# Causal attention on Trainium2: output of the first batch moved to the last group, bias by GpSimd, row transfer, a growing lead

## The chip, the cores and the metric

The kernel runs on one core of one Trainium2 chip. The metric is device time in microseconds (us) of one execution. The program is a chain of eight layers (four attentions, four feed-forward layers); the change lies in the seventh, the causal attention of layer L3, and in two small places that prepare its output bias.

Engines are named as the profile names them: PE is TensorE's matmul, PEld its weight load, DVE is VectorE, ACT is ScalarE, POOL is GpSimd, SP is SyncE, which issues the transfers (DMAs) here. SBUF is the on-chip working memory of 128 partitions; PSUM holds matmul results in eight banks of 128 x 512 fp32.

## The reference

```python
def _L3_attn_ref(x, Wq, bq, Wk, bk, Wv, bv, Wp, bp):      # 16 heads of 8
    q, k, v = (heads(Wq, bq), heads(Wk, bk), heads(Wv, bv))
    q = _apply_rope(q, cos, sin)
    k = _apply_rope(k, cos, sin)
    att = jnp.einsum('bhqd,bhkd->bhqk', q, k) * (1.0 / np.sqrt(D))
    att = jnp.where(causal[None, None], att, NEG_BIG)
    att = jax.nn.softmax(att, axis=-1)
    y = jnp.einsum('bhqk,bhkd->bhqd', att, v)
    y = y.transpose(0, 2, 1, 3).reshape(B, T, C)
    return jnp.einsum('btc,oc->bto', y, Wp) + bp

x = x + _L3_attn_ref(_layernorm(x, axis=-1), L3_attn_Wq, ..., L3_attn_Wp, L3_attn_bp)
x = x + _L3_ffn_ref(_layernorm(x, axis=-1), ...)
```

Here x is 2 batches x 1024 tokens x 128 features, in fp32. The residual x stays in SBUF through all layers, as `c.x` (128 partitions, 16 tiles of 128 tokens, 128 features).

## The kernel before

The softmax needs each query's largest score before the exponential. The kernel computes the scores twice. The *first scores* have queries on the partitions, so DVE can take the row maximum along the free dimension (L1896). The *second scores* have keys on the partitions, which is the layout that the product with the values needs; there the maximum is subtracted by three extra rows of the query operand, the *rows of tops*: the maximum split into three bf16 parts, against rows of -1 in the key operand.

The 32 (batch, head) pairs are handled in `QUADS` = 8 groups of four heads; groups 0 to 3 are batch 0, groups 4 to 7 batch 1. A group has

- 24 first-score units (`first` on PE at L1739 and L1744, `maxima` on DVE at L1896). A unit is up to 128 queries x 512 keys for two heads; PE writes it into one of two PSUM buffers and DVE reads it from there. After the 24th unit of a group DVE combines and splits the maxima (L1899, L772 to L780).
- one turn of the tops (`turn_tops`, 16 transposes, L1753) into one of the same two PSUM buffers, and two DVE copies of three partitions each from there into the query operand `q_stack` (`copy_rows`, L1907).
- 20 steps of second scores (`second`, L1772 and L1777, into a ring of three banks), each with two exponentials on ACT (L1865), and the products with the values (`attend`, L1790).
- two `norm` items: ACT copies the accumulated values out of PSUM (L1872), PE transposes them (L1799), DVE divides by the softmax's sum (L1915, L1920).

After a batch's four groups its output is made in two halves: `turn` (transpose of the attention's result, L1807, copied to SBUF at L1925) and `project` (L1817: product with the output weights; L1818: a one-row product that adds the output bias), and `add` (L1931) adds the result to the residual.

Each engine runs its own instruction list, in the order in which the Python program writes it; engines meet only at semaphores. The order is written by hand: within a group, step `x` of 0 to 19 issues second scores, then the first-score units that `per_step[x]` gives, then, at fixed steps, tops (`rows_at` = 13), values (`attend_at`), norms (`norm_at`), output items (`turn_at`, `project_at`). The units of group n's steps belong to the *next* groups: the lead is `ahead` = 11 units beyond the next group's 24. Before the first step a prologue runs 24 + 11 = 35 units with no second scores, and the tops of group 0 after the 26th of them.

All first-score units, tops, norms and output items are *items* of one list that alternates between the two PSUM buffers. PE may claim item i when DVE has taken item i - 2 (semaphore `taken`); for the item two places behind the tops PE also waits for the second of the two row copies (`second_rows`). `second(n, 0)`, the first step of group n, waits for group n's rows. Batch 0's output items stand in group 4, at steps 8 to 11; batch 1's come at the end, after the last norm. The next layer starts when the block of this one has ended on all engines.

SP's list in this block stores the last rotated queries and keys to DRAM and loads them back as stacked rows for batch 1; GpSimd has no work in the block. The exponential's table is loaded on ACT by the first exponential.

Of the kernel before, what the change touches and what calls it, by code (L numbers as in the profile page):

```python
# [13 lines left out]
P = 128  # L14
# [1584 lines left out]
def causal_attention(nc, c, q_stack, k_stack, v, raw, w_out, b_out, stacked, parts, pending):  # L1599
# [14 lines left out]
    ahead = 11  # L1614
    per_step = [1, 1, 1, 2, 1, 1, 1, 2, 1, 1, 1, 2, 0, 0, 1, 2, 2, 1, 2, 1]
# [4 lines left out]
    rows_at, norm_at, turn_at, project_at = 13, (12, 26), (8, 10, 12, 14), (9, 11, 13, 15)  # L1620
    with ExitStack() as ctx:
# [13 lines left out]
        o, ot = c.xn, c.xt  # L1635
        first_ps = [c.ps[:, 2 * k:2 * k + 2, :] for k in range(2)]
# [6 lines left out]
        inverted = sem("inverted")  # L1643
# [15 lines left out]
        def units_of_step(n, x):  # L1659

            m = (n + 1) * per_quad + ahead
            lo, hi = sum(per_step[:x]), sum(per_step[:x + 1])
            return [u for u in range(m + lo, m + hi) if u < QUADS * per_quad]

        def tops_of_step(n, x):
            return x == rows_at and n + 1 < QUADS
# [9 lines left out]
        def out_items(n, x):  # L1676

            if n != quads_per_batch:
                return []
# [5 lines left out]
        def positions():  # L1685

            where, count = {}, 0
            for n in range(-1, QUADS):
                for x in range(steps):
                    if n < 0 and x:  # L1690
                        continue
                    for u in range(per_quad + ahead) if n < 0 else units_of_step(n, x):
# [16 lines left out]
        tops_at = {i: item[1] for item, i in at_item.items() if item[0] == "tops"}  # L1709

        @block.sync
        def _(sp):
# [4 lines left out]
            load_rows(sp, scratch, (q_stack, k_stack), written, stacked, 1)  # L1717

        @block.tensor
        def _(pe):  # L1720
            def claim(*item):

                i = at_item[item]
                if i >= 2:
                    pe.wait_ge(taken, i - 1)
                    if i - 2 in tops_at:
                        pe.wait_ge(second_rows, tops_at[i - 2] + 1)
# [29 lines left out]
            def second(n, x):  # L1757
                iq, jj, p = second_steps[x]
                gp = 2 * n + p
                if x == 0:  # L1760
                    pe.wait_ge(taken, at_item["tops", n] + 1)
                    pe.wait_ge(second_rows, n + 1)
# [47 lines left out]
            def project(b, g):  # L1810
# [3 lines left out]
                for j in range(TPC):  # L1814
                    t = b * TPB + g * TPC + j
                    part = out[:, 0, j * P:(j + 1) * P]
                    pe.matmul(part, ot[:, t * P:(t + 1) * P], w_out[:, :], start=True, stop=False)  # L1817
                    mm = pe.matmul(part, c.ones_row[:, :], b_out[:, :], start=False, stop=True)  # L1818
# [9 lines left out]
            for u in range(per_quad + ahead):  # L1828
# [26 lines left out]
        def _(act):  # L1855
# [17 lines left out]

            act.wait_ge(setup, 4)
# [7 lines left out]
            copy_u(QUADS - 1, 1)  # L1882

        @block.vector
        def _(dve):
# [18 lines left out]
            def copy_rows(n):  # L1904
                src = serve("tops", n)
                for h in range(2):
                    dve.tensor_copy(q_stack[top_rows(h), 2 * n:2 * n + 2, :],  # L1907
                                    src[top_rows(h), :, :].bitcast(BF16)).then_inc(taken if h == 0 else second_rows, 1)
# [13 lines left out]
            def copy_turned(b, g):  # L1922
                src = serve("turn", b, g)
                at = b * SEQ + g * BANK
# [1045 lines left out]
```

## Time and profile before

| | us |
|---|---|
| median of 3 runs | 2154.8 (2152.25 to 2159.75) |
| the profiled execution, its own time | 2152.91 |
| its span (first to last instruction) | 2151.1 |
| busy in the span: PE | 1741.6 |
| busy: DVE | 1443.6 |
| busy: ACT | 1034.5 |
| busy: POOL | 162.3 |
| mean granted TensorE clock | 0.894 |

The span is the profiled execution from its first to its last instruction; the 1.8 us around it belong to its time. Busy times are unions over an engine's instructions and do not add up across engines. The granted clock is 1.00 at the upper level (2.4 GHz) and 0.50 at the lower (1.2 GHz). The causal attention's block runs from about 1641 to 1948 us of the span.

### The profile page before, as it was taken

How to read it: one execution, taken by the hardware profiler on the slowest of the kernel's cores; microseconds unless marked ns; L12 is line 12 of the kernel's file. 1: busy time of each engine (PE TensorE's matmuls, PEld its weight loads, DVE VectorE, ACT ScalarE, POOL GpSimd, SP SyncE). 2: the span in 40 equal slices, each digit the busy share in tenths (PEclk: the TensorE clock that was granted, in tenths of full speed). 3: DMA queues.
4: the chain of work that ended last, by engine and by line, in shares of the span. 5: the costliest groups of instructions: out<-in, count | busy, mean ns of one | idle time of the engine just before them, and what ended most of it. 6: DMA issues, size and time to landing. Idle time of an engine off the chain costs nothing. (4 is left out here: it accounts for less than half of the span.)

```text
span 2151.1 us, 43345 instructions
## 1 busy us (share of the span) xinstructions
PE 1741.6 (81%) x17443; PEld 992.5 (46%) x17443; DVE 1443.6 (67%) x2804; ACT 1034.5 (48%) x1918; POOL 162.3 (8%) x143
## 2 busy tenths in 40 slices
PE   4535689999997499974689999999685788886998
PEld 2414344444443366652245545555452444444665
DVE  5788556656663677787987788760348888734666
ACT  4223256646664222231487788788220566572221
POOL 0000002101212200031000000000222000000000
PEclk9767889999998599976799999999786799996999
DMA  1000000000000000028000000000108100000001
GB/s 39 1 0 0 29 1 1 1 1 1 1 1 1 8 16 21 18 85 177 1 2 2 2 2 2 2 2 3 37 28 197 21 2 2 2 2 8 22 18 31
DMA packets 32101, 42.60 MB, mean 20 GB/s; under 512 B 3876, under 2 KB 23608, under 8 KB 31800
## 3 DMA queue, kind: packets, MB, share of 16 engines
q1 hardware_dynamic: 31928, 40.13, 7.5%
q8 instruction: 129, 2.11, 0.4%
q14 instruction: 44, 0.36, 0.1%
HBM read 26.49 MB, written 13.63 MB: 19 GB/s over the span
## 5 line engine op out<-in xcount | busy, mean ns | idle before, releaser
L2562 DVE TENSOR_REDUCE blm_tops<-psum 128x16 f32<-128x1024 f32 x256 | 301.6, 1220 | 50.9 <-PE psum L2328 50.2
L2482 ACT ACTIVATE blm_e<-psum 128x512 f32<-128x512 f32 x512 | 271.1, 603 | 34.7 <-PE psum L2358 34.0
L982 ACT ACTIVATE wide_e<-psum,wide_minus_top 128x1024 f32<-128x1024 f32 x128 | 143.2, 1119 | 135.2 <-DVE wide_minus_top L1070 135.2
L1865 ACT ACTIVATE cau_e<-psum 128x512 f32<-128x512 f32 (+1 forms) x320 | 160.5, 555 | 85.4 <-PE psum L1772 61.7
L1896 DVE TENSOR_REDUCE cau_tops<-psum 128x2 f32<-128x1024 f32 (+1 forms) x192 | 174.0, 953 | 22.8 <-PE psum L1744 11.6
L1070 DVE TENSOR_REDUCE wide_minus_top<-psum 128x1 f32<-128x1024 f32 x128 | 150.8, 1220 | 54.8 <-PE psum L886 54.8
L439 DVE SCALAR_TENSOR_TENSOR x_res<-psum,moe_comb,x_res 128x128 f32<-128x128 f32 x528 | 148.6, 345 | 37.1 <-PE psum L382 35.9
L886 PE MATMUL psum<-wide_kt,wide_qt 64*128 64x512 f32 x512 | 153.7, 658 | 23.8 <-ACT wide_e L982 13.2
L382 PEld LDWEIGHTS psum<-moe_w,moe_prod 128*128 128x128 f32 x1056 | 138.6, 192 | 62.4 <-issue 62.1
L1075 DVE COPY wide_et<-psum 128x512 f32<-128x512 f32 x128 | 88.5, 692 | 91.8 <-PE psum L902 88.4
L392 PE MATMUL psum<-x_norm_t,moe_w 128*128 128x512 f32 x264 | 138.1, 606 | 9.5 <-DMA moe_w<-in_l3f_weights_dram 8.7
L2328 PE MATMUL psum<-blk_k_stack,blk_q_stack 64*128 64x512 bf16 x512 | 105.9, 420 | 47.6 <-DVE blm_tops L2562 30.3
L382 PE MATMUL psum<-moe_w,moe_prod 128*128 128x128 f32 x1056 | 139.4, 275 | 0.0
L2368 PE MATMUL psum<-blm_e,blk_v 128*32 128x256 f32 x2048 | 137.3, 385 | 0.3 <-ACT blm_e L2482 0.3
L2353 PE MATMUL psum<-blk_q_stack,blk_k_stack 64*128 64x256 bf16 x1024 | 129.2, 275 | 9.7 <-ACT blk_ut L2503 3.9
L394 PE MATMUL psum<-x_norm_t,moe_w 128*128 128x512 f32 x264 | 136.7, 600 | 0.0
L2358 PE MATMUL psum<-blk_mask_t,blk_hot 64*128 64x256 bf16 x1024 | 127.4, 270 | 0.0
L918 PE MATMUL psum<-wide_et,wide_v 128*64 128x512 f32 x512 | 126.0, 616 | 0.8 <-ACT wide_outs L997 0.8
L902 PEld LDWEIGHTS psum<-identity,wide_e 64*128 64x128 f32 x2048 | 84.7, 141 | 79.8 <-issue 78.8
L414 ACT ACTIVATE moe_gated<-psum,moe_w 128x512 f32<-128x512 f32 x68 | 46.7, 687 | 135.5 <-PE psum L392 135.5
L1739 PE MATMUL psum<-rot_k_stack,rot_q_stack 64*128 64x512 bf16 (+3 forms) x384 | 68.8, 365 | 39.6 <-DVE cau_tops L1896 18.7
L414 ACT ACTIVATE moe_gated<-psum 128x512 f32<-128x512 f32 x64 | 38.2, 597 | 130.2 <-PE psum L392 130.2
(349 smaller groups left out, 2909.2 us busy)
## 6 DMA issues: line engine op xcount, KB each, us to landing
moe_w<-in_l1f_weights_dram SPq DMA_DIRECT2D x17, 193.5 KB, 2.3
rows_blk<-blk_ut SPq DMA_DIRECT2D x8, 384.0 KB, 5.0
rows_rot<-rot_parts SPq DMA_DIRECT2D x8, 384.0 KB, 4.7
moe_w<-in_l3f_weights_dram SPq DMA_DIRECT2D x16, 192.0 KB, 2.3
rows_blk<-blk_ut SPq DMA_DIRECT2D x8, 256.0 KB, 4.9
blk_q_stack<-rows_blk SPq DMA_DIRECT2D x8, 256.0 KB, 9.3
blk_k_stack<-rows_blk SPq DMA_DIRECT2D x8, 256.0 KB, 11.9
rows_rot<-rot_parts SPq DMA_DIRECT2D x8, 256.0 KB, 4.9
```

The lines of the kernel that those rows point to most:

```text
L382: mm = pe.matmul(y_ps[g % 2][:, j * P:(j + 1) * P], prod[g % 2][:, j * P:(j + 1) * P], w[k][:, 2 * P:3 * P], start=True, stop=True)
L392: pe.matmul(a_ps[g % 2], w[k][:, 0:P], x, start=True, stop=True).then_inc(a_ready, 1)
L394: pe.matmul(b_ps[g % 2], w[k][:, P:2 * P], x, start=True, stop=True).then_inc(b_ready, 1)
L439: op = dve.scalar_tensor_tensor(c.x[:, t, :], y_ps[g % 2][:, j * P:(j + 1) * P], comb[:, t, e:e + 1] if isinstance(e, int) else comb[:, t, ...
L886: mm = pe.matmul(score_bank(T, h, half), qt[rows, hp, t * P:(t + 1) * P], kt[rows, hp, half * BANK:(half + 1) * BANK], start=True, stop=True)
L982: act.activation(e[h][:, :, :], score_ps(T, h), ACT.Exp, bias=minus_top[:, T, h:h + 1], accum_out=l[:, T, h:h + 1]).then_inc(exp_ready, 1)
L1070: dve.tensor_reduce(minus_top[:, T, h:h + 1], score_ps(T, h), AX.XY, ALU.max, negate=True).then_inc(top_ready, 1)
L1865: act.activation(out[:, 0:width], second_ps[(unit + h) % 3][:, 0:width], ACT.Exp, scale=SCALE).then_inc(exp_done, 1)
L1896: dve.tensor_reduce(tops[:, lo // BANK, p, t, :], src[:, :, 0:hi - lo], AX.X, ALU.max).then_inc(taken, 1)
L2368: mm = pe.matmul(av_ps[32 * j:32 * j + 32, h * 2 * P:(h + 1) * 2 * P], v_window(n, 2 * p + h, 4 * half + j), e[(16 * n + part) % 3][:, h, ...
L2482: act.activation(out, shared("exp", n, x, h), ACT.Exp, scale=SCALE).then_inc(exp_done, 1)
L2562: dve.tensor_reduce(tops[:, 2 * p:2 * p + 2, t, lo // BLK:(lo + BANK) // BLK], src.rearrange("p h (b j) -> p h b j", j=BLK), AX.X, ALU.max ...
```

## The change

1. **Output of batch 0** moves from group 4 to group 7, the last one, which has no first scores: `turn` at steps 4 and 8, `project` at steps 6 and 10.
2. **Output bias**: the one-row products (L1818) go. GpSimd adds the bias, now loaded as 128 equal rows, to all of `c.x` with one instruction, once DVE has taken the first item; `add` waits for it.
3. **Rows of tops**: DVE copies the whole turned tile (128 partitions) once, into `staged`, and SP sends the three rows of each half into `q_stack` by two DMAs per group. The claim of an item no longer waits for rows; `second(n, 0)` waits for both DMAs.
4. **Lead**: the prologue runs 24 + 3 = 27 units. The steps of groups 0 to 3 hold 26 units each instead of 24, so that the lead is 3, 5, 7, 9 and from group 4 on 11, as before. Each of these groups has its own list of units by step, and the next group's tops are turned at step 16, 15, 14 and 13.
5. ACT runs one exponential of one column ahead of its first wait.

```diff
-    ahead = 11
-    per_step = [1, 1, 1, 2, 1, 1, 1, 2, 1, 1, 1, 2, 0, 0, 1, 2, 2, 1, 2, 1]
+    paces = [[2, 1, 2, 1, 2, 1, 2, 1, 2, 1, 2, 1, 2, 1, 0, 0, 0, 1, 2, 2],
+             [1, 2, 1, 2, 1, 2, 1, 2, 1, 2, 1, 2, 1, 0, 0, 0, 1, 2, 2, 2],
+             [1, 1, 2, 1, 2, 1, 1, 2, 1, 2, 1, 2, 0, 0, 0, 1, 2, 2, 2, 2],
+             [1, 1, 1, 2, 1, 1, 1, 2, 1, 1, 1, 2, 0, 0, 2, 2, 2, 2, 2, 1],
+             [1, 1, 1, 2, 1, 1, 1, 2, 1, 1, 1, 2, 0, 0, 1, 2, 2, 1, 2, 1]]
+    aheads = [3]
+    for n in range(QUADS):
+        aheads.append(aheads[n] + sum(paces[min(n, len(paces) - 1)]) - per_quad)
-    rows_at, norm_at, turn_at, project_at = 13, (12, 26), (8, 10, 12, 14), (9, 11, 13, 15)
+    rows_at, norm_at, turn_at, project_at = (16, 15, 14, 13), (12, 26), (4, 8), (6, 10)
+        staged = c.xt[:, SEQ:2 * SEQ].bitcast(BF16).rearrange("p (a i) -> p a i", a=2)
 def units_of_step(n, x):
-            m = (n + 1) * per_quad + ahead
+            pace = paces[min(n, len(paces) - 1)]
+            m = (n + 1) * per_quad + aheads[n]
 def tops_of_step(n, x):
-            return x == rows_at and n + 1 < QUADS
+            return n + 1 < QUADS and x == rows_at[min(n, len(rows_at) - 1)]
 def out_items(n, x):
-            if n != quads_per_batch:
+            if n != QUADS - 1:
 # SP
+            for n in range(QUADS):
+                sp.wait_ge(taken, at_item["tops", n] + 1)
+                for h in range(2):
+                    sp.dma_start(out=q_stack[top_rows(h), 2 * n:2 * n + 2, :], in_=staged[top_rows(h), :, :]).then_inc(
+                        second_rows, 16)
 # PE: claim, second, project
-                    if i - 2 in tops_at:
-                        pe.wait_ge(second_rows, tops_at[i - 2] + 1)
-                    pe.wait_ge(taken, at_item["tops", n] + 1)
-                    pe.wait_ge(second_rows, n + 1)
+                    pe.wait_ge(second_rows, 32 * (n + 1))
-                    pe.matmul(part, ot[:, t * P:(t + 1) * P], w_out[:, :], start=True, stop=False)
-                    mm = pe.matmul(part, c.ones_row[:, :], b_out[:, :], start=False, stop=True)
+                    mm = pe.matmul(part, ot[:, t * P:(t + 1) * P], w_out[:, :], start=True, stop=True)
 # ACT
+            act.activation(sums[0][:, 0:1], c.eps[:, :], ACT.Exp)
             act.wait_ge(setup, 4)
 # GpSimd
+            pool.wait_ge(taken, 1)
+            pool.tensor_tensor(c.x[:, :, :], c.x[:, :, :], b_out[:, :].unsqueeze(1).to_broadcast([P, TILES, D]),
+                               ALU.add).then_inc(biased, 1)
 # DVE
-            def copy_rows(n):
+            def stage_rows(n):
                 src = serve("tops", n)
-                for h in range(2):
-                    dve.tensor_copy(q_stack[top_rows(h), 2 * n:2 * n + 2, :],
-                                    src[top_rows(h), :, :].bitcast(BF16)).then_inc(taken if h == 0 else second_rows, 1)
+                wait_from(dve, second_rows, 32 * n)
+                dve.tensor_copy(staged, src.bitcast(BF16)).then_inc(taken, 1)
 # DVE: copy_turned, add
+                if b:
+                    dve.wait_ge(second_rows, 32 * QUADS)
+                dve.wait_ge(biased, 1)
 # the load of the bias
-    ... s.tile("l3a_b_out", [1, P])
+    ... s.tile("l3a_b_out", [P, P])
-    o["l3a_b_out"] = i["L3_attn_bp"][None]
+    o["l3a_b_out"] = np.broadcast_to(i["L3_attn_bp"], (P, D))
```

## Rows read from the trace of the kernel before

**Rows 1.** Busy time by stretch: stretch, length, PE, PEld, DVE, ACT, POOL, clock, DMA, GB/s.

```profile
1643.20:1680.56 37.36, 22.59 (x178) 9.54 (x179) 32.99 (x42) 0.00 (x0) 0.00 (x0) 0.50 0.79 175
1680.56:1713.50 32.94, 27.56 (x410) 14.93 (x414) 26.36 (x35) 21.18 (x41) 0.00 (x0) 0.88 0.01 2
...
1744.60:1775.70 31.10, 27.36 (x444) 14.13 (x447) 26.41 (x37) 20.75 (x43) 0.00 (x0) 1.00 0.01 2
...
1806.80:1850.10 43.30, 39.13 (x484) 21.51 (x488) 29.14 (x41) 20.93 (x44) 0.00 (x0) 0.88 0.01 2
...
1881.20:1908.20 27.00, 24.59 (x398) 12.18 (x393) 18.44 (x27) 20.73 (x43) 0.00 (x0) 1.00 0.01 2
1908.20:1934.10 25.90, 21.46 (x320) 9.59 (x320) 1.10 (x4) 20.91 (x44) 0.00 (x0) 0.93 0.01 2
1934.10:1948.30 14.20, 12.28 (x71) 8.13 (x60) 3.21 (x6) 0.95 (x2) 0.00 (x0) 0.75 0.00 0
```

**Rows 2.** Groups by line and shape, PE, group 4: count, busy us, mean ns, idle before.

```profile
L1817 PE MATMUL psum<-rot_out_l3a_w_out,x_norm_t 128*128 128x128 f32 x16 | 4.2, 346 | 0.3 <-DVE x_norm_t L1925 0.3
L1818 PE MATMUL psum<-rot_out_l3a_b_out,ones_row 1*128 1x128 f32 x16 | 3.9, 322 | 0.0
...
L1807 PE MATMUL psum<-identity,x_norm 128*128 128x128 f32 x8 | 1.8, 361 | 0.0
```

**Rows 3.** Busy time by stretch, group 4's output and the tail.

```profile
1820.00:1824.00 4.00, 3.67 (x23) 2.33 (x21) 1.82 (x2) 1.56 (x3) 0.00 (x0) 1.00 0.00 0
...
1828.00:1832.00 4.00, 3.17 (x25) 1.42 (x25) 1.80 (x4) 0.24 (x1) 0.00 (x0) 0.50 0.01 4
...
1938.00:1941.00 3.00, 3.00 (x16) 2.07 (x14) 0.71 (x2) 0.00 (x0) 0.00 (x0) 1.00 0.00 0
1941.00:1948.00 7.00, 6.50 (x20) 4.37 (x18) 1.15 (x2) 0.00 (x0) 0.00 (x0) 0.51 0.00 0
```

**Rows 4.** Timeline, PE and DVE, the tail's projections.

```profile
1938.16 0.46 PE L1817 MATMUL psum<-rot_out_l3a_w_out,x_norm_t 128*128 128x128 f32 x2
1938.55 0.48 PE L1818 MATMUL psum<-rot_out_l3a_b_out,ones_row 1*128 1x128 f32 x2
...
1947.54 0.69 DVE L1931 TENSOR_TENSOR x_res<-x_res,psum 128x512 f32<-128x512 f32 x1 [5.10 <-PE psum L1818]
```

**Rows 5.** Timeline, end of the prologue.

```profile
1670.72 2.48 DVE L1907 COPY rot_q_stack<-psum 3x2048 bf16<-3x2048 bf16 x2 [1.39 <-PE psum L1753]
...
1680.89 0.42 PE L1772 MATMUL psum<-rot_q_stack,rot_k_stack 64*128 64x256 bf16 x2
...
1681.93 1.28 ACT L1865 ACT_TABLE_LOAD   x1 [49.88 <-PE psum L1777]
```

**Rows 6.** DMA issues by line: count, KB each, median us from issue to landing.

```profile
rot_k_stack<-rows_rot SPq DMA_DIRECT2D x8, 128.0 KB, 10.1
...
moe_l3f_gate<-in_l3f_gate_dram SPq DMA_DIRECT2D x1, 4.0 KB, 1.8
```

**Rows 7.** Busy time by stretch, as the last loads of batch 1 land.

```profile
1672.00:1676.00 4.00, 1.93 (x14) 0.67 (x14) 3.95 (x4) 0.00 (x0) 0.00 (x0) 0.50 0.24 43
```

**Rows 8.** Groups of the whole span (page, part 5): the maxima.

```profile
L1896 DVE TENSOR_REDUCE cau_tops<-psum 128x2 f32<-128x1024 f32 (+1 forms) x192 | 174.0, 953 | 22.8 <-PE psum L1744 11.6
```

**Rows 9.** One line's instructions with min/median/max ns: subtractions beside GpSimd, an addition alone.

```profile
L774 POOL TENSOR_TENSOR prep_rot_rest<-prep_rot_full,rot_parts x4: 1202/1206/1213, 1604.6 to 1635.5; 128x512 f32<-128x512 f32 x4
L774 DVE TENSOR_TENSOR prep_rot_rest<-prep_rot_full,rot_parts x4: 1519/1522/1525, 1604.8 to 1635.7; 128x512 f32<-128x512 f32 x4
L1531 DVE TENSOR_TENSOR prep_rot_full<-prep_rot_full,prep_rot_turned x8: 691/692/693, 1600.4 to 1634.0; 128x512 f32<-128x512 f32 x8
```

**Rows 10.** Timeline, group 2: the row copies, and PE behind them.

```profile
1765.38 2.48 DVE L1907 COPY rot_q_stack<-psum 3x2048 bf16<-3x2048 bf16 x2 [0.74 <-PE psum L1753]
...
1768.01 0.39 PE L1739 MATMUL psum<-rot_k_stack,rot_q_stack 64*128 64x512 bf16 x2 [0.68 <-DVE rot_q_stack L1907]
...
1771.17 0.39 PE L1739 MATMUL psum<-rot_k_stack,rot_q_stack 64*128 64x512 bf16 x2 [0.79 <-DVE cau_tops L1896]
```

More of the change, by code:

```diff
@@ L1642, in causal_attention @@
         s2_done, exp_done, av_step, u_copied = sem("s2"), sem("exp"), sem("av_step"), sem("u")
-        inverted = sem("inverted")
+        inverted, biased = sem("inverted"), sem("biased")
         block = ctx.enter_context(nc.Block())
@@ L1659, in units_of_step @@
         def units_of_step(n, x):
-            m = (n + 1) * per_quad + ahead
-            lo, hi = sum(per_step[:x]), sum(per_step[:x + 1])
+            pace = paces[min(n, len(paces) - 1)]
+            m = (n + 1) * per_quad + aheads[n]
+            lo, hi = sum(pace[:x]), sum(pace[:x + 1])
             return [u for u in range(m + lo, m + hi) if u < QUADS * per_quad]
         def tops_of_step(n, x):
-            return x == rows_at and n + 1 < QUADS
+            return n + 1 < QUADS and x == rows_at[min(n, len(rows_at) - 1)]
         def values_of_step(n, x):
@@ L1691, in positions @@
                         continue
-                    for u in range(per_quad + ahead) if n < 0 else units_of_step(n, x):
+                    for u in range(per_quad + aheads[0]) if n < 0 else units_of_step(n, x):
                         where["first", u], count = count, count + 1
@@ L1708, in causal_attention @@
         at_item = positions()
-        tops_at = {i: item[1] for item, i in at_item.items() if item[0] == "tops"}
         @block.sync
@@ L1827, in _ @@
             pe.wait_ge(setup, 4)
-            for u in range(per_quad + ahead):
+            for u in range(per_quad + aheads[0]):
                 first(u)
@@ L1882, in _ @@
             copy_u(QUADS - 1, 1)
+        @block.gpsimd
+        def _(pool):
+            pool.wait_ge(taken, 1)
+            pool.tensor_tensor(c.x[:, :, :], c.x[:, :, :], b_out[:, :].unsqueeze(1).to_broadcast([P, TILES, D]),
+                               ALU.add).then_inc(biased, 1)
         @block.vector
@@ L1943, in _ @@
             dve.wait_ge(setup, 4)
-            for u in range(per_quad + ahead):
+            for u in range(per_quad + aheads[0]):
                 maxima(u)
                 if u == per_quad + 1:
-                    copy_rows(0)
+                    stage_rows(0)
             for n in range(QUADS):
@@ L1952, in _ @@
                     if tops_of_step(n, x):
-                        copy_rows(n + 1)
+                        stage_rows(n + 1)
                     for m, half in norms_of_step(n, x):
@@ L2784, in rotated_out @@
     s = Stage(c, ctx, "rot_out")
-    return s, [s.tile("l3a_masks", [P, 6 * P]), s.tile("l3a_w_out", [P, P]), s.tile("l3a_b_out", [1, P])]
+    return s, [s.tile("l3a_masks", [P, 6 * P]), s.tile("l3a_w_out", [P, P]), s.tile("l3a_b_out", [P, P])]
 def stage_l3_prepare(nc, c, stacks, stacked, parts, out_weights, s, w, tables, clears):
```

## The prediction

> **What bounds the kernel now.** I read the busy time by stretch first, cut at the first second scores of each group [rows 1]. The block has a prologue of 37.4 us, eight groups and a tail of 14.2 us. The reader is to see three things. In the prologue DVE is busy 33.0 of 37.4 us and ACT not at all: DVE's maxima are the bound, and every unit of the lead is paid at about their price. In an ordinary group (groups 1, 2, 3 and 5 all last 31.1 us; group 2 stands for them) PE is busy 27.4, DVE 26.4 and ACT 20.8 us: no engine is full, and the 3.7 us in which PE waits are hand-overs of PE with DVE and ACT. Group 4, which holds batch 0's output, lasts 43.3 us, and PE is busy 39.1 of them; group 7, without first scores, lasts 25.9, close to ACT's 20.9 us, and PE is idle 4.4 us in it.
>
> Next I read what group 4's PE does that the others' doesn't: projections 4.2 us, bias products 3.9 us, transposes 1.8 us [rows 2]. The rest of the 12.2 us is the clock: it stands at 1.00 while the first projection runs (PE busy 3.67 of 4.00 us) and at 0.50 a few us later; the same follows in the tail, 1.00 during the first projection and 0.51 behind it [rows 3].
>
> **The change part by part**, against the profiled execution's own 2152.9 us (its span of 2151.1 and 1.8 around it; the median of the runs shown is 1.9 us above it).
>
> *Prologue, fewer units.* Up to the 26th unit and the tops nothing changes, so DVE's copy still starts at 1670.7 [rows 5]. It is now one copy instead of two; the pair takes 2.48 us, so one takes 1.24 and ends at 1672.0. I assume that 128 partitions cost what 3 do, since the elements per partition are the same; the other bound is the two copies' 2.48. Then SP issues two DMAs of 12 KB. No row shows such a transfer out of SBUF into SBUF. The nearest by size is the 4 KB load, 1.8 us to landing; the far one is a 128 KB row load, 10.1 us [rows 6]. Batch 1's loads are on the same queue and drain just then (DMA share 0.24 in 1672 to 1676) [rows 7]. Nothing is behind these DMAs on SP but the next group's. I take landing at 1675.3, about 0.8 us for two issues, 1.8 to land and 0.7 of queue. PE waits there with the second scores of step 0, and behind them on PE stand all further first scores, so DVE runs dry for some 2 us. Those second scores started at 1680.6, the start of the second stretch of [rows 1]: **-5.3 us** (ends -6.1 without queue, and -2.7 with the slowed maxima of the next paragraph).
>
> *GpSimd's bias.* The nearest row is GpSimd's subtraction of 128x512, 1.21 us, so four times that, 4.8 us from about 1644 on, long before the first `add`. Beside it run DVE's maxima. A DVE subtraction beside GpSimd took 1.52 us, an addition alone 0.69 [rows 9]. If the maxima were stretched likewise by 2.2, 4.8 us would do 2.2 us of work: +2.6. The other end is 0, and I take it: the maxima read PSUM and have no second SBUF operand. The load of 128 rows instead of one is hidden by the layer norm ahead, at nothing.
>
> The Trainium skill, "SBUF — State Buffer", section "SBUF: two separate sides", says that GpSimd and DVE lock each other out of a shared port only when the DVE instruction runs in a two-port mode or has two SBUF inputs. By that rule the maxima lose nothing; by the row's ratio alone it would be the +2.6. The subtraction's row agrees with the rule's first half, and no row here shows maxima beside GpSimd.
>
> *Group 0.* ACT's table load of 1.28 us, which stands between the first scores and the first exponential [rows 5], moves into the prologue, under ACT's 49.9 us of waiting. But group 0 also gets two more units and begins with a dry DVE. I take **-0.3 us** (ends -1.3 and +2.1, the latter from the next paragraph).
>
> *Groups 1 to 3.* Each gains two units: on DVE 2 x 0.95 us [rows 8]; on PE about 2 x 0.25, from groups 5 and 6, where 11 units fewer make PE's time 27.4 - 24.6 = 2.8 us shorter [rows 1]. Each loses one copy, 1.24 us of DVE. So DVE's sum rises from 26.4 to 27.1 and PE's from 27.4 to 27.9, of 31.1. The copies now make PE wait 0.68 us directly and 0.79 us a little later [rows 10]. On one side both go and only PE's 0.5 is added: -1.0. On the other the two units come back at the prologue's price, 37.4/35 = 1.07 each: +2.1. Three steps without units let DVE idle while the tops are turned, and steps with alternating two and one units put PE behind DVE, so I take **0** for each.
>
> *The wait for the rows.* In group 2 the copies start at 1765.4 and the next group at 1775.7: 10.3 us, less 1.2 for the copy, 9.1 for a transfer of 0.8 + 1.8 = 2.6 us. With the tops at step 16 three steps (4.7 us) are lost, which leaves 4.4. Cost 0, with 1.8 us to spare in the tightest place.
>
> *Group 4.* Without the output it is like group 2: 43.3 - 31.1 = **-12.2 us**. It and group 5 also save one copy with no units added: **-1.2 us each** (ends -1.5, the two waits of [rows 10], and 0). Group 6 has few units and nothing behind its copies: 0.
>
> *Group 7.* Two transposes and two projections come in. A projection at full clock is half of what it was: the tail's pairs follow each other by 0.4 us [rows 4], and four tiles without bias are four pairs, 1.6 us. A transpose item is some 0.6 us at full clock, an estimate from the 1.8 us of two in group 4, part of them at the low clock. PE gets 2 x 1.6 + 2 x 0.6 = 4.4 us in a group where it is idle 4.4: the lower end is 0. The upper is what the same items cost group 4, 12.2 less 3.9 of bias products, 8.3. A step of ACT is 20.9/20 = 1.05 us. The items at steps 4 and 10 stand where no value products are issued, and PE's second scores take some 0.4 us there: the transpose is covered, the projection leaves 0.95. At steps 6 and 8 value products fill PE, and 1.6 + 0.6 come on top: 3.15, and 0.15 for hand-overs. **+3.3 us**.
>
> *Tail.* From 1938.16 to 1947.54 PE does 16 matmul pairs, half of them bias [rows 4]: 9.4 us. With the first eight at 0.4, at full clock, 6.2 us are left for the last eight, 0.77 each at the low one. The eight that stay take 3.2 us if the clock stays up (-6.2), or 1.6 + 3.1 = 4.7 if it falls behind the first four (-4.7). Between them I take **-5.2 us**.
>
> Sum: -5.3 - 0.3 + 0 - 12.2 - 1.2 - 1.2 + 3.3 - 5.2 = -22.1, so 2130.8 by the profiled execution; for a median I say 2131.
>
> **The rivals.**
>
> *The lead comes back.* The eight units taken out of the prologue cost groups 0 to 3 as much as they did there: 4 x 2.1 instead of -0.3, 8.7 us less gain, 2139.5. For it: DVE is at 26.4 of 31.1 us and idles in the unit-free steps. Against: one copy goes.
>
> *The clock falls in the last group.* The projections there are followed by the lower clock, as in both places of [rows 3]: group 7 +8.3, tail -4.7, gain 16.6, 2136.3. For it: the two places. Against: with the bias products gone, half of the stretch that preceded the fall is gone too.
>
> The Trainium skill, "TensorE: Matmul & The Clock Gate", section "What's actually happening", has the lower clock as the resting state and activity as what lifts it. By that rule a last group with more PE work keeps the clock, and this rival is void; the row disagrees so far, since the clock fell behind a stretch with PE busy 3.67 of 4.00 us.
>
> *Everything hides.* Groups 0 to 3 reach PE's bound (-1.0 each, -1.3 more in group 0), groups 4 and 5 save 1.5 each, group 7 +1, tail -6.2: gain 5.3 + 5.3 + 12.2 + 3.0 - 1.0 + 6.2 = 31.0, 2122.
>
> *The rows arrive late, slower than before.* Place: the wait of each group's first step. If a transfer landed like the 128 KB loads, after 10.1 us, the slack of 4.4, 6.0, 7.5 and four times 9.1 us, less 0.8 for issue, would be short by 6.5, 4.9, 3.4 and 4 x 1.8, together 22.0, and the first group would start 7.6 later: 29.6 - 22.1 = +7.5, 2160.4. It outweighs the gain from about 9.2 us to landing. Against: after 1676 the queue is empty (DMA share 0.01 per group, [rows 1]).
>
> *The lead does not shorten the prologue*, because the landing is late only there: gain 16.8, 2136.
>
> **How the numbers follow.** Chances: forecast 0.44 (its own range 2126 to 2135), lead comes back 0.18, clock 0.14, everything hides 0.16, short prologue lost 0.04, late rows 0.03, none of these 0.01. The range 2120 to 2143 holds the hiding case and both rivals with a few us for their joint occurrence. A change is told from none beyond 0.3%, 6.5 us. All cases but the late rows lie below 2148; 0.02 of them I move to no change, for mishaps that meet, with the 0.01 of none. Faster 0.94, same 0.03, slower 0.03.
>
> **What would show it.** The first second scores near 1675 and the table load before 1660. Groups 0 to 3 near 31 us each; over 32 is the lead coming back. Group 4 below 31. Group 7 near 29 with four output items, its clock above 0.9. The tail's block end some 8 to 9 us after its first norm, with 8 projection records per half. GpSimd's addition near 5 us before 1655, with maxima beside it as long as later ones. The forecast is wrong if group 4 keeps more than 32 us, or if PE's second scores of step 0 wait on DMAs after the first group.

## The result, and the profile after

| | before, us | after, us |
|---|---|---|
| median of 4 runs each, on one chip | 2156.24 (2152.25 to 2159.75) | 2125.57 (2124.25 to 2127.34) |
| profiled execution, its own time | 2152.91 | 2126.53 |
| its span | 2151.1 | 2124.7 |

The ratio is 0.9861, 95% interval 0.9843 to 0.9879: faster by 30.7 us in the medians and by 26.4 between the two profiled executions, to which the sum of the prediction belongs (before's was 3.3 below its median).

The table of stages below is worked out from starts and ends of instructions in the traces, in us. The prologue (prol) goes from the first maximum to the weight load of the first second scores (their first matmul starts up to 0.4 later), a group (g0 to g7) to the same load of the next group, group 7 to the end of the last exponential, the tail to the end of the last `add`. The block is their sum. It starts up to 6.5 us earlier or later from run to run, so kernels are compared by block and not by the whole time. The changed kernel and its repeat after2 differ by 1.3 us, nearly all of it in the prologue and group 0; groups 1 to 7 and the tail repeat within 0.02.

```
run         prol    g0     g1     g2     g3     g4     g5     g6     g7    tail   block
before     36.75  33.39  31.11  31.11  31.11  43.24  31.11  26.81  26.03  13.77  304.42
after      31.21  31.22  32.22  30.97  31.34  30.05  30.04  26.80  26.45   6.46  276.76
after2     31.92  31.79  32.22  30.97  31.34  30.05  30.05  26.82  26.46   6.46  278.07
bias_back  31.23  31.42  32.22  30.96  31.34  30.04  30.04  26.81  33.91  12.89  290.87
bias_128   31.46  31.43  32.22  30.97  31.34  30.05  30.04  26.81  28.23   8.23  280.79
out_g4     31.22  31.20  32.22  30.96  31.34  35.27  30.04  26.81  24.74   6.46  280.28
bias_only  36.75  34.17  31.11  31.10  31.10  37.38  31.10  26.81  26.20   6.46  292.18
lead11     35.34  30.53  30.05  30.04  30.05  30.04  30.04  26.80  26.44   6.46  275.79
no_preload 31.20  33.24  32.22  30.97  31.33  30.05  30.05  26.81  26.45   6.46  278.78
rows_dve   29.45  31.88  33.39  32.19  32.59  31.12  31.11  26.81  26.45   6.46  281.43
rows0_dve  29.43  31.21  32.22  30.97  31.35  30.05  30.05  26.81  26.45   6.46  275.00
lead3r     29.42  30.84  30.41  30.41  30.41  30.41  30.41  30.33  26.41   6.46  275.51
lead7r     32.72  30.25  29.40  29.40  29.40  29.40  29.40  28.33  26.45   6.46  271.22
lead7ro    32.72  30.06  29.39  29.40  29.40  29.40  29.40  28.33  25.29   6.46  269.84
```

Of the 27.7 us that the block got shorter, 13.2 are group 4's, 7.3 the tail's, 5.5 the prologue's, 2.2 group 0's and 1.1 group 5's; groups 1 to 3 together grew by 1.2, group 7 by 0.4. What each part of the change is worth is another question; the experiments answer it.

The changed kernel's busy time by stretch, as in [rows 1]: prologue, groups 0, 1, 4 and 7, and the tail.

```profile
1644.70:1675.90 31.20, 17.63 (x140) 7.41 (x136) 25.81 (x34) 0.00 (x0) 4.50 (x1) 0.50 0.93 206
1675.90:1707.10 31.20, 27.29 (x420) 14.18 (x420) 25.43 (x34) 20.39 (x41) 0.00 (x0) 0.95 0.01 3
1707.10:1739.40 32.30, 28.44 (x454) 14.47 (x452) 27.39 (x39) 20.77 (x42) 0.00 (x0) 1.00 0.01 3
...
1801.70:1831.70 30.00, 27.22 (x444) 14.11 (x440) 25.09 (x36) 20.88 (x43) 0.00 (x0) 1.00 0.02 3
...
1888.60:1915.00 26.40, 23.45 (x344) 11.82 (x344) 3.86 (x8) 20.99 (x43) 0.00 (x0) 1.00 0.01 2
1915.00:1921.50 6.50, 4.61 (x48) 3.56 (x44) 3.21 (x6) 0.59 (x2) 0.00 (x0) 1.00 0.00 0
```

The granted clock is 1.00 in group 7 and the tail, where [rows 1] had 0.93 and 0.75: here it does not fall before the block's end. Group 7 carries 24 more matmuls than before (344 against 320) in half a microsecond more; its PE busy time is 23.45 of 26.4 us.

The timeline at the prologue's end, which answers to [rows 5] (start, length, engine, line, instruction; in brackets the idle time before it and what ended it):

```profile
1642.35 1.28 ACT L1883 ACT_TABLE_LOAD   x1 [9.82 <-PEq L1409]
...
1671.63 1.23 DVE L1923 COPY x_norm_t<-psum 128x2048 bf16<-128x2048 bf16 x1 [1.38 <-PE psum L1764]
1672.89 1.55 SPq L1729 DMA_DIRECT2D rot_q_stack<-x_norm_t  x2
...
1675.92 0.39 PE L1782 MATMUL psum<-rot_q_stack,rot_k_stack 64*128 64x256 bf16 x2 [3.68 <-DMA rot_q_stack<-x_norm_t]
```

One copy of 128 partitions takes 1.23 us, half of the two copies of three partitions (2.48). The two issues take 1.55. The profile gives no landing time for these transfers; PE, which waits for them, starts 1.48 us behind the issues, after 3.68 us of waiting. In all the groups that follow nothing on PE waits for these transfers: in the waits by releaser from 1675 us to the block's end this is the only one (us in sum, count, longest):

```profile
PE psum L1782 <- DMA rot_q_stack<-x_norm_t: 3.7, 1, 3.7
```

The tail's timeline, which answers to [rows 4]:

```profile
1918.71 2.03 PE L1827 MATMUL psum<-rot_out_l3a_w_out,x_norm_t 128*128 128x128 f32 x16
1919.87 0.69 DVE L1949 TENSOR_TENSOR x_res<-x_res,psum 128x512 f32<-128x512 f32 x1 [0.41 <-PE psum L1827]
1920.78 0.69 DVE L1949 TENSOR_TENSOR x_res<-x_res,psum 128x512 f32<-128x512 f32 x1 [0.21 <-PE psum L1827]
```

The same tail's projections and transposes as groups by line and shape (count, busy us, mean ns):

```profile
L1827 PE MATMUL psum<-rot_out_l3a_w_out,x_norm_t 128*128 128x128 f32 x16 | 2.0, 280 | 0.0
L1817 PE MATMUL psum<-identity,x_norm 128*128 128x128 f32 x8 | 1.2, 276 | 0.3 <-DVE x_norm L1935 0.3
```

Each product is two records, so 16 records are the eight tiles, 2.03 us for them, 0.25 each; from start to start they are 0.22 us apart in the trace. Ahead of the change the first product and its bias product started 0.39 apart, with the clock at 1.00 [rows 3, 4]. That is the place to look at next: without their one-row neighbours the products are not only half as many, each is also quicker. The same two lines in group 7 of the changed kernel:

```profile
L1827 PE MATMUL psum<-rot_out_l3a_w_out,x_norm_t 128*128 128x128 f32 x16 | 2.2, 281 | 0.0
...
L1817 PE MATMUL psum<-identity,x_norm 128*128 128x128 f32 x8 | 1.3, 286 | 0.0
```

GpSimd's addition, and the maxima beside it, by line from 1645 to 1650 us (shortest, median and longest in ns):

```profile
L1897 POOL TENSOR_TENSOR x_res<-x_res,rot_out_l3a_b_out x1: 4499/4499/4499, 1645.2 to 1645.2; 128x2048 f32<-128x2048 f32 x1
L1912 DVE TENSOR_REDUCE cau_tops<-psum x7: 415/957/1225, 1644.7 to 1649.9; 128x2 f32<-128x1024 f32 x3, 128x2 f32<-128x256 f32 x2, 128x2 f32<-128x512 f32 x1, 128x2 f32<-128x768 f32 x1
```

The same seven maxima of the kernel before, from 1644 to 1649 us, with GpSimd idle:

```profile
L1896 DVE TENSOR_REDUCE cau_tops<-psum x7: 416/958/1226, 1643.8 to 1649.0; 128x2 f32<-128x1024 f32 x3, 128x2 f32<-128x256 f32 x2, 128x2 f32<-128x512 f32 x1, 128x2 f32<-128x768 f32 x1
```

They agree to a nanosecond: GpSimd's addition costs the maxima beside it nothing.

### The profile page after: what moved, and what is told of

It is laid out like the page before. It is cut to its first block and busy times, and to the rows that moved or that the text cites. A ratio compares the mean times of both kernels' runs of the same rounds, so it can differ in the third digit from the quotient of the medians.

```text
span 2124.7 us, 43296 instructions
## 1 busy us (share of the span) xinstructions
PE 1718.8 (81%) x17411; PEld 978.7 (46%) x17411; DVE 1433.8 (67%) x2796; ACT 1034.6 (49%) x1919; POOL 166.8 (8%) x144
## 5 line engine op out<-in xcount | busy, mean ns | idle before, releaser
L2500 ACT ACTIVATE blm_e<-psum 128x512 f32<-128x512 f32 x512 | 271.2, 603 | 35.0 <-PE psum L2376 34.2
L886 PE MATMUL psum<-wide_kt,wide_qt 64*128 64x512 f32 x512 | 153.6, 657 | 23.8 <-ACT wide_e L982 13.4
L2371 PEld LDWEIGHTS psum<-blk_q_stack,blk_k_stack 64*128 64x128 bf16 x1024 | 52.9, 94 | 97.8 <-ACT blm_e L2500 48.2
```

Source lines behind the costliest of these rows:

```text
L886: mm = pe.matmul(score_bank(T, h, half), qt[rows, hp, t * P:(t + 1) * P], kt[rows, hp, half * BANK:(half + 1) * BANK], start=True, stop=True)
L2371: pe.matmul(out[h][:, at:at + 2 * P], k_stack[rows_of(h), gp, keys], q_stack[rows_of(h), gp, q], start=True, stop=False)
L2500: act.activation(out, shared("exp", n, x, h), ACT.Exp, scale=SCALE).then_inc(exp_done, 1)
```

## The experiments

Each kernel but the last two was run once. "Block +3.5" says that its block is 3.5 us longer than the changed kernel's 276.76. The repeat alone moves the prologue by 0.7 and group 0 by 0.6 us, so a smaller difference there shows nothing.

**bias_back**: the changed kernel with the one-row bias products in place of GpSimd's addition.

```diff
-                    mm = pe.matmul(part, ot[:, t * P:(t + 1) * P], w_out[:, :], start=True, stop=True)
+                    pe.matmul(part, ot[:, t * P:(t + 1) * P], w_out[:, :], start=True, stop=False)
+                    mm = pe.matmul(part, c.ones_row[:, :], b_out[:, :], start=False, stop=True)
...
-            pool.tensor_tensor(c.x[:, :, :], c.x[:, :, :], b_out[:, :].unsqueeze(1).to_broadcast([P, TILES, D]),
-                               ALU.add).then_inc(biased, 1)
```

> The changed kernel with the output bias back on TensorE as one-row products; GpSimd's addition is gone, all else stays. Theory: the one-row products slow the products between them (0.41 us each instead of the 0.25 that the changed kernel's tail shows) and the granted clock falls behind them. Then from the last exponential to the last addition it takes 11 to 14 us instead of 6.5, group 7 lasts 30 us or more instead of 26.5, a stretch at 0.50 shows in or right behind them, and the whole is 8 to 13 us slower. Rival: only the number of products counts; 16 more at 0.25 us, the clock stays at 1.00, tail 8.5 us, group 7 28.5 us, 4 us slower.

Measured: block +14.1, group 7 33.9, tail 12.9; the whole run 2140.2. That is the theory, with more than its 8 to 13 us. The sixteen tiles' products by line (ns as above), then stretches: group 7, two parts of it, and the tail.

```profile
L1827 PE MATMUL psum<-rot_out_l3a_w_out,x_norm_t x32: 275/377/582, 1896.1 to 1932.5; 128*128 128x128 f32 x32
L1828 PE MATMUL psum<-rot_out_l3a_b_out,ones_row x32: 270/372/578, 1896.4 to 1933.2; 1*128 1x128 f32 x32
```

```profile
1888.10:1922.00 33.90, 30.95 (x361) 15.78 (x362) 3.85 (x8) 20.77 (x42) 0.00 (x0) 0.90 0.01 1
...
1904.00:1908.00 4.00, 4.00 (x16) 2.75 (x14) 0.00 (x0) 0.88 (x3) 0.00 (x0) 0.69 0.00 0
1908.00:1912.00 4.00, 4.00 (x41) 1.72 (x44) 0.69 (x1) 1.38 (x4) 0.00 (x0) 0.50 0.00 0
...
1922.00:1934.40 12.40, 10.52 (x56) 7.27 (x48) 3.21 (x6) 0.59 (x1) 0.00 (x0) 0.80 0.00 0
```

While the clock is at 1.00 the first of a product's two records takes 377 ns and the second 275, those of a one-row product 372 and 270; at 0.50 they take 577 to 582 and 417 to 422. From start to start the products are 0.41 to 0.42 us apart at 1.00 (the first of four products is followed sooner). The granted clock goes to 0.50 inside a stretch in which PE is busy 4.00 of 4.00 us. Against the changed kernel the bias products are worth half of the block's gain.

**bias_128**: the same count of bias products, but over 128 rows: the identity times a bias tile of 128 equal rows.

```diff
-                    mm = pe.matmul(part, ot[:, t * P:(t + 1) * P], w_out[:, :], start=True, stop=True)
+                    pe.matmul(part, ot[:, t * P:(t + 1) * P], w_out[:, :], start=True, stop=False)
+                    mm = pe.matmul(part, c.ident[:, :], b_out[:, :], start=False, stop=True)
...
-            pool.tensor_tensor(c.x[:, :, :], c.x[:, :, :], b_out[:, :].unsqueeze(1).to_broadcast([P, TILES, D]),
-                               ALU.add).then_inc(biased, 1)
```

> As the run with the bias back on TensorE, but each second product has 128 rows (identity times the bias in 128 equal rows), so that there are as many products and as much accumulation, of the full height. Theory (the single row is what costs): 0.25 us per product, clock at 1.00, tail 8.5 us, group 7 28.5 us, 4 us slower than the changed kernel. Rival (a second product that accumulates into the same place costs, whatever its height): as slow as the one-row form, tail 11 to 14 us, 8 to 13 us slower.

Measured: block +4.0, group 7 28.2, tail 8.2, clock 1.00, as the theory says. Products by line, then group 7 and the tail:

```profile
L1827 PE MATMUL psum<-rot_out_l3a_w_out,x_norm_t x32: 275/275/377, 1894.5 to 1921.2; 128*128 128x128 f32 x32
L1828 PE MATMUL psum<-rot_out_l3a_b_out,identity x32: 275/275/275, 1894.7 to 1921.4; 128*128 128x128 f32 x32
```

```profile
1886.00:1914.20 28.20, 25.25 (x360) 13.58 (x360) 3.86 (x8) 20.98 (x43) 0.00 (x0) 1.00 0.01 2
1914.20:1922.40 8.20, 6.36 (x64) 5.34 (x60) 3.20 (x6) 0.58 (x1) 0.00 (x0) 1.00 0.00 0
```

In group 7 and the tail, where the changed kernel repeats within 0.02, bias_back is 13.9 us longer and bias_128 3.6. So the number of products costs 3.6, and the form, one row between products of 128, the other 10.3, with the low clock that goes with it. An estimate of the two: from pair to pair of product and bias product it is 0.83 us in bias_back at clock 1.00 and 0.45 in bias_128, so 16 pairs make 6.1 of the 10.3, and the rest is left for the clock.

**out_g4**: the changed kernel with batch 0's output back in group 4.

```diff
-            if n != QUADS - 1:
+            if n != quads_per_batch:
```

> The changed kernel with the first batch's output back in group 4 (steps 4, 6, 8 and 10), still without bias products. Theory (the price of group 4 was the bias form and the clock, not the place): group 4 lasts 32 to 34 us at clock 1.00 instead of 30.05, group 7 24.5 to 25.5 instead of 26.5, total within 2 us of the changed kernel. Rival (the place costs, since TensorE and VectorE have no room there): group 4 38 us or more, total 6 us slower or more.

Measured: block +3.5, between theory and rival; group 4 35.27 (+5.2), group 7 24.74 (-1.7). Groups 4 and 7:

```profile
1797.30:1832.50 35.20, 30.74 (x467) 16.95 (x464) 27.57 (x40) 20.86 (x43) 0.00 (x0) 1.00 0.01 3
```

```profile
1889.40:1914.10 24.70, 20.36 (x320) 9.08 (x320) 1.10 (x4) 21.00 (x43) 0.00 (x0) 1.00 0.01 2
```

Against after's group 4, PE has 3.5 us more work and 1.7 us more idle time. The place is worth 3.5 us, once the bias products are gone. Group 7 has the same 320 matmuls here as in the kernel before, and lasts 24.74 us at 1.00 instead of 26.03 at 0.93 [rows 1].

**bias_only**: the kernel before, with GpSimd's bias alone.

> The kernel before with one part alone: bias by GpSimd, output left in group 4, lead of 11, rows copied by VectorE. Theory: group 4 falls from 43.2 to 34 us (plus or minus 1.5) with the clock at 1.00, the tail from 13.8 to 6.5 us, whole 15 to 18 us faster than before. Rival (length only): group 4 at 39, tail at 10 us, 8 us faster.

Measured: block -12.2 against the kernel before, a miss: the tail is 6.46 as expected, but group 4 took 37.4. Two stretches in it, then group 7:

```profile
1824.00:1828.00 4.00, 2.83 (x45) 1.95 (x44) 3.47 (x9) 2.23 (x6) 0.00 (x0) 1.00 0.00 0
1828.00:1832.00 4.00, 3.23 (x27) 1.87 (x28) 1.74 (x4) 0.00 (x0) 0.00 (x0) 0.65 0.02 4
...
1904.90:1931.00 26.10, 21.77 (x320) 9.40 (x320) 1.10 (x4) 20.93 (x43) 0.00 (x0) 0.93 0.01 2
```

With its output items at four successive steps the clock still fell once in group 4, for 3.4 us, and ACT stood still meanwhile. It fell a second time in group 7, again for 3.4 us, though no output item stands there; group 7 of the kernel before had such a fall too. Here there were no one-row products, so these are not the only thing that a fall can follow. In out_g4, whose group 4 has the same list of units but its rows by transfer and its output items two steps apart, the clock stayed at 1.00, in group 7 as well.

**lead11**: the changed kernel with the lead of 11 units from the start.

```diff
+    paces = [[1, 1, 1, 2, 1, 1, 1, 2, 1, 1, 1, 2, 0, 0, 1, 2, 2, 1, 2, 1]]
+    aheads = [11]
...
+    rows_at, norm_at, turn_at, project_at = (13,), (12, 26), (4, 8), (6, 10)
```

> The changed kernel with the lead undone: 35 units in the prologue, 24 in every group, tops at step 13; output, bias, transfer and table load as changed. Theory (the eight units cost groups 0 to 3 as much as the prologue saves): prologue 35.5 us to the first second scores instead of 31.2, groups 1 to 3 at 30.05 each instead of 32.2, 31.0, 31.3, group 0 about 30, so the block (first maximum to last addition) is 275 to 277 us, as the changed kernel's 276.8. Rival (the lead pays 5 us): block 281 to 282.

Measured: block 275.8, which is 1.0 *below* the changed kernel and 2.3 below after2: prologue +4.1, groups 0 to 3 together -5.1. The growing lead brings no gain; that it costs something is not clear of the 1.3 between the two runs of the changed kernel. Prologue, groups 0 and 1:

```profile
1644.40:1679.70 35.30, 21.87 (x170) 8.86 (x166) 31.56 (x41) 0.00 (x0) 4.50 (x1) 0.50 0.82 183
1679.70:1710.20 30.50, 27.14 (x414) 14.29 (x414) 25.67 (x35) 20.29 (x41) 0.00 (x0) 0.94 0.01 3
1710.20:1740.30 30.10, 27.32 (x444) 14.15 (x441) 25.31 (x36) 20.83 (x43) 0.00 (x0) 1.00 0.01 2
```

Eight units cost the prologue 4.1 us and not the 1.07 each of [rows 1]: with them PE has work beside the transfer of the first rows, and none of its waits there is for the transfer. At lead 11 the transfer shortens the prologue by 1.4 (36.75 in bias_only to 35.34); at lead 3 it lengthens it by 1.8 (rows0_dve, below).

**no_preload**: the changed kernel without ACT's early exponential.

```diff
-            act.activation(sums[0][:, 0:1], c.eps[:, :], ACT.Exp)
```

> The changed kernel without ScalarE's early exponential, so that the table load stands before the first real exponential again. Theory (TensorE waits for that exponential at step 2, so the load is paid in full): group 0 1.3 us longer, 32.5 instead of 31.2, nothing else moves. Rival (VectorE bounds group 0 and hides it): group 0 within 0.4 us of 31.2.

Measured: group 0 +2.0 where 1.3 was expected. The table load is back between scores and exponentials. Its row among the groups by line (count, busy us, mean ns, idle before), and group 0:

```profile
L1874 ACT ACT_TABLE_LOAD x1 | 1.3, 1283 | 44.8 <-PE psum L1787 44.8
```

```profile
1676.20:1709.40 33.20, 30.26 (x420) 15.77 (x420) 25.75 (x34) 21.67 (x42) 0.00 (x0) 0.81 0.01 2
```

Beside the 1.28 us, the clock rose 43.7 us after the first maximum instead of 34.1, and group 0's mean is 0.81 instead of 0.95. In after2 it rose at 41.1 with the load early, so its moment varies by itself; against after2's group 0 the load costs 1.45 us. Over all traces the three kernels without the early load (before, bias_only, no_preload) have the clock up 8.1, 10.6 and 12.5 us after the first second scores; ten of the eleven with it have it up after 2.9 to 5.5, and after2 after 9.1. So the late load goes with a late rise, but it is not all that decides.

**rows_dve**: all rows by two DVE copies into `q_stack`, no transfers.

```diff
# the two DMAs on SP go, PE waits for `taken`
...
-                wait_from(dve, second_rows, 32 * n)
-                dve.tensor_copy(staged, src.bitcast(BF16)).then_inc(taken, 1)
+                for h in range(2):
+                    dve.tensor_copy(q_stack[top_rows(h), 2 * n:2 * n + 2, :],
+                                    src[top_rows(h), :, :].bitcast(BF16)).then_inc(taken if h == 1 else second_rows, 1)
```

> The changed kernel with the rows of tops copied by VectorE, two copies of three partitions, in place of one copy and two DMAs. Theory: groups 4 and 5 return to 31.1 us each (30.05 with the transfer), groups 1 to 3 grow by 1 us each, but the first second scores come 1.7 us earlier, since they don't wait for a DMA behind the batch loads: prologue 29.5 instead of 31.2. Block 3 to 4 us longer. Rival (the transfer is worth nothing beyond the one copy in group 4 and 5): block 1 us longer or less.

Measured: block +4.7, above the 3 to 4 expected; groups 1 to 5 each +1.07 to +1.25, about the price of the second copy of 1.23 us; but the prologue 1.8 *shorter*, since its rows arrive sooner.

**rows0_dve**: group 0's rows by DVE, the others' by transfer.

```diff
# SP's DMAs begin with group 1, PE waits for `taken` in group 0
...
+                if n == 0:
+                    for h in range(2):
+                        op = dve.tensor_copy(q_stack[top_rows(h), 0:2, :], src[top_rows(h), :, :].bitcast(BF16))
+                    op.then_inc(taken, 1)
+                    return
```

> The changed kernel with group 0's rows alone copied by VectorE; groups 1 to 7 by transfer. Theory (the first group's wait is the DMA's 3.7 us idle of TensorE): prologue 29.5 instead of 31.2 us, group 0 up to 0.5 us longer, block 1.2 to 1.7 us shorter than the changed kernel's 276.8. Rival (VectorE is the bound there, and its second copy takes what the wait gives): block within 0.5 us.

Measured: prologue 29.43, block 275.00, -1.8, just past the theory. Timeline, end of the prologue:

```profile
1668.28 2.46 DVE L1927 COPY rot_q_stack<-psum 3x2048 bf16<-3x2048 bf16 x2 [1.38 <-PE psum L1764]
1670.80 0.39 PE L1785 MATMUL psum<-rot_q_stack,rot_k_stack 64*128 64x256 bf16 x2 [1.91 <-DVE rot_q_stack L1927]
```

PE waits 1.91 us instead of 3.68. The transfer pays where something lies beside it, and costs where PE stands before it.

**lead3r** and **lead7r**: rows0_dve with a lead that does not grow, 3 or 7 units, 24 units in each group, the tops at step 16 or 14.

```diff
+    paces = [[2, 1, 2, 1, 2, 1, 2, 1, 2, 1, 2, 1, 2, 1, 0, 0, 0, 1, 1, 1]]   # lead3r
+    aheads = [3]
...
+    paces = [[1, 1, 2, 1, 2, 1, 1, 2, 1, 2, 1, 2, 0, 0, 0, 1, 2, 1, 2, 1]]   # lead7r
+    aheads = [7]
```

> The kernel with group 0's rows by VectorE, and a lead that stays at 3: 24 units in every group, 21 of them before the tops at step 16; group 6 has 21 units instead of 13. Theory (groups 0 to 3 pay for the two extra units each, and late groups have room): groups 1 to 5 30.0 to 30.6 us, group 6 29 to 30 instead of 26.8, block 272.5 to 274.5 instead of 275.0. Rival (the dense front of 21 units in 14 steps is what costs, not the count): groups 1 to 5 stay at 31 to 32 us, block 276 or more.

> As the run with a lead of 3, but a lead of 7 throughout: 17 units before the tops at step 14, 17 units in group 6. Theory: prologue 2 us longer than with 3 (31.5 us), groups 1 to 5 at 30.05, group 6 28 us; block 273 to 275. Rival (dense front): with 7 it is gone and with 3 it isn't, so this one is at least 2 us better than a lead of 3.

Measured: lead3r's groups 1 to 5 are 30.41, as its theory says, but group 6 is 30.33 instead of 29 to 30, and the block of 275.5 lies between theory and rival. lead7r's groups are 29.40 and its block 271.2, shorter than forecast and 4.3 below lead3r's, which is the rival's sign. A full group of each, lead3r's first:

```profile
1705.10:1735.50 30.40, 27.66 (x442) 13.98 (x444) 25.15 (x36) 20.67 (x42) 0.00 (x0) 1.00 0.01 3
```

```profile
1703.90:1733.30 29.40, 27.13 (x444) 14.03 (x441) 25.25 (x36) 20.77 (x43) 0.00 (x0) 1.00 0.01 3
```

(The second is of lead7ro, whose groups 1 to 6 equal lead7r's within 0.01.) The same 24 units cost 30.41, 30.05 (lead11) or 29.40 us by where they stand: with 21, 15 and 17 of them ahead of the tops. DVE is busy 25.2 to 25.3 us in all three. PE is busy 27.7, 27.3 and 27.1, and idle 2.7, 2.8 and 2.3: lead7r is the shortest by its hand-overs, lead3r the longest by PE's own time. (The leads differ with the lists, 3, 11 and 7; the runs do not separate the two.) Against lead7r the changed kernel's group 2 has the same list ahead of the tops and two units more behind them: 30.97 to 29.40, 0.79 us for each unit.

**lead7ro** and **after2**: lead7r with batch 0's output items at steps 3 and 4 (`turn`) and 9 and 10 (`project`), and the changed kernel again, both timed on one chip. The edit is against the changed kernel, as are the two before it.

```diff
-    rows_at, norm_at, turn_at, project_at = (16, 15, 14, 13), (12, 26), (4, 8), (6, 10)
+    rows_at, norm_at, turn_at, project_at = (14,), (12, 26), (3, 4), (9, 10)
...
```

> The kernel with the lead of 7 and group 0's rows by VectorE, and batch 0's output items at steps 3, 4, 9 and 10 of group 7, where no value products are issued, instead of 4, 6, 8 and 10. Theory (an output item costs what it adds beside value products, and nothing where TensorE waits for ScalarE): group 7 25.2 to 25.8 us instead of 26.45, block 270.0 to 270.7; 33 to 35 us off the block of before, ratio to before 0.984. Rival (group 7 is bound by ScalarE wherever the items stand): group 7 within 0.3 us of 26.45.

> The changed kernel itself, on the same chip and against the same runs as the kernel with the lead of 7: block 276.8 us as in its first profile, ratio to before 0.987; the kernel with the lead of 7 is 6 to 7 us below it.

Measured: lead7ro 2116.39 (2114.38 to 2119.86, 5 runs), ratio to the kernel before 0.9829 (0.9815 to 0.9842); after2 2125.68 (2121.22 to 2127.22, 4 runs), ratio 0.9862 (0.9846 to 0.9878). The intervals do not overlap: lead7ro is the best kernel of this study. Its group 7 is 25.29, as its theory says; its block of 269.84 is 0.2 below the forecast, after2's of 278.07 is 1.3 above, so they are 8.2 apart and not 6 to 7. lead7ro's group 7:

```profile
1879.20:1904.50 25.30, 23.59 (x344) 11.89 (x344) 3.86 (x8) 21.14 (x43) 0.00 (x0) 1.00 0.01 2
```

## Why the prediction was right, and where its sizes were off

The direction, the range and the places were right; the forecast was 2131 where 2125.6 was measured, 0.4 below the forecast's own range of 2126 to 2135. By its terms:

| step | forecast | measured |
|---|---|---|
| prologue | -5.3 | -5.5 |
| group 0 | -0.3 | -2.2 |
| groups 1 to 3 | 0 | +1.2 |
| group 4 | -13.4 | -13.2 |
| groups 5 and 6 | -1.2 | -1.1 |
| group 7 | +3.3 | +0.4 |
| tail | -5.2 | -7.3 |
| sum of the block | -22.1 | -27.7 |

The span got 26.4 shorter: the block began 0.9 later and 0.4 came behind it. Tail and group 0 lie outside the ends that the prediction gave them (-6.2 to -4.7, and -1.3 to +2.1).

- **Tail and group 7** are the mis-sized terms, 5.0 of the block's 5.6 us. The sum put a product at 0.4 us, read from the tail's pairs at full clock [rows 4]. That spacing was made by the one-row neighbour: alone, or beside a product of 128 rows, products start 0.22 us apart (after, bias_128). The tail of 3.2 us of products became 2.03. In group 7, as many projections and transposes are 2.2 and 1.3 us, 3.5 instead of the 4.4 that were reckoned. And the term of +3.3 left out a gain: by out_g4, group 7 without output items lasts 24.74 us at 1.00, where the kernel before had 26.03 with a fall of the clock for 3.4 us. So the items cost 1.7, and 1.3 of it came back because that fall was gone. Its 0.93 stood in [rows 1].
- **The clock rival** was void: 1.00 from 34.1 us after the first maximum to the block's end. Its argument "half of the stretch is gone too" pointed the right way, but not to the cause: the same number of 128-row products keeps the clock, one-row products lose it (bias_back, bias_128). By the traces, the clock fell in or within 0.7 us behind one-row products in both batches of the kernel before and of bias_back; the tails of the twelve kernels without them all stayed at 1.00. The Trainium skill, "TensorE: Matmul & The Clock Gate", section "What's actually happening", has the lower clock as the default and activity as what lifts it. The changed kernel agrees (PE busy 23.45 of 26.4 us, 1.00); bias_back does not, if the profile's busy time is taken for activity: its clock went to 0.50 with PE busy 4.00 of 4.00 us.
- **Group 4** came out in size, and the chain of kernels divides it: the bias alone 5.9 (before to bias_only), the rows and the spread of the items 2.1 (bias_only to out_g4), the place 5.2 (out_g4 to after), of which group 7 takes back 1.7. For the whole block the same three steps are 12.2, 11.9 (with the lead and the table load) and 3.5 us. The sum had the -12.2 whole, for the output out of the group; it did not separate the bias products, with what they do to the clock, from the place. (Its reading that what is left of the 12.2 beside the three busy times is the clock's part falls short: those busy times hold records at the low clock too.)
- **Prologue**: the copy cost 1.23, as assumed for 128 partitions, and the second scores began at 1675.92 (forecast near 1675.3) in spite of a first maximum 0.9 later. The two issues took 1.55 us where 0.8 was reckoned, and PE started 1.48 behind them where 2.5 was (1.8 to land and 0.7 of queue): 3.0 in all against 3.3, by two errors that nearly cancel. (The lower end without queue is -6.0 by the prediction's own terms, not -6.1.) That the transfer was still 1.8 us dearer than DVE's own copies there (rows0_dve) the sum did not ask.
- **Group 0**: table load 1.3, and the clock up 2.9 us after the first second scores instead of 8.1. The sum had set the load against two more units, and had no term for the clock.
- **Groups 1 to 3**: the lead came back, as the rival said, by 1.5 us a group on average (32.22, 30.97 and 31.34 against 30.05 in lead11); the copy's gain of 1.2 (rows_dve) paid for most of that. So the forecast of 0 came near by two parts that cancel. With group 0 the lead took back 5.1 us, more than the 4.1 that it saved in the prologue (lead11): the prologue's -5.3 was right as a stage, but not as a gain of the fewer units.
- **The wait for the rows** behind the first group: none, as forecast.
- **GpSimd's bias**: 4.50 us (estimate 4.8), and the maxima unchanged. The Trainium skill, "SBUF — State Buffer", section "SBUF: two separate sides", has only DVE instructions with two SBUF inputs or in a two-port mode collide with GpSimd; the maxima's 415/957/1225 ns against 416/958/1226 agree, and the bound of +2.6 falls.

Taken out of the changed kernel one at a time, the bias by GpSimd is worth 14.1 us of the block, the transfer 4.7, the place 3.5, the early load 2.0 and the lead -1.0. They make 23.3 of the 27.7, so the parts are not independent; the transfer's effect on the prologue, which changes its sign with the lead, is one case.

What stays open: why a one-row product slows the 128-row product beside it, and what the falls followed that had no one-row products (bias_only's groups 4 and 7, and group 7 of the kernel before). A hint at the first: only the first of a product's two records is long, and in the changed kernel's group 7 such a record of 377 ns stands at 1902.45, right behind products of 64 rows. That the change in the number of rows is what costs was not tested. On the second: before its fall in group 7 the kernel before has three waits of PE for ACT, of 0.34, 0.69 and 0.80 us; out_g4 has the same three, and its clock stayed at 1.00.

## What to carry to other kernels

A matmul that contracts one row was not a cheap one here: look at the start-to-start distance of its neighbours, and at the granted clock behind it, before you price an edit by the number of products. A longer lead costs prologue once, but it is also the cover for a transfer; price the units where they go (0.8 us each in a group here), not only where they are taken away. The same units by another list and lead were worth up to 1.0 us a group. Where a stage's clock is below 1.00 in the rows of before, ask what the change will do to that stage by the clock alone (1.3 us in group 7).

## What the runs showed of the hardware that was not expected

- One-row fp32 products between 128-row ones slow both, already at a granted clock of 1.00: the first of a product's two records takes 377 ns (372 for the one-row product), the second 275 (270), and the products start 0.41 to 0.42 us apart (bias_back); between 128-row products it is 275 ns and 0.22 us (bias_128).
- The clock fell to 0.50 during 4.00 us of unbroken PE work (bias_back). It also fell, for 3.4 us, where no one-row product stood (bias_only, groups 4 and 7).
- A DVE copy from PSUM to bf16 takes the same 1.23 us for 3 and for 128 partitions of 2048 elements.
- Of two 3-partition transfers inside SBUF each issue took 0.64 to 0.85 us, and the engine that waited for them went on 1.48 us after the second issue (after, group 0).
